# A fused depthwise convolution and block transform: the group variance on ScalarE, the per-image kernel computation in other slots, four buffers for the first statistics

## What was changed

- `LEAD` is 60 pairs instead of 56. The statistics of these first pairs are loaded into four buffers (the two `xs` and, before the first store needs them, the two `ot`); later ones use the two `xs` as before.
- The two products for the means become one product with eight columns; VectorE adds the two channels' columns while it reads PSUM (`moments`, a reduction in place of a copy).
- The squared mean, the difference (with a relu as its floor) and the root are taken by ScalarE, in `deviation`; VectorE's three small operations for them are gone, and epsilon is added by the root's bias and in `scale_and_bias`.
- The parts of `mlp` sit in slots 1, 2, 3, 4, 6, 8, 9 and 10 instead of 4 to 10. VectorE's parts come behind `moments` and the second `rows_out`; those that read no PSUM bank come behind `scale_and_bias`, and before the patches of the next duo.
- In the first image, 18 instead of 24 pairs' statistics stand among the parts, and the rest of the now 28 behind the first patches.

```diff
--- before.py
+++ after.py
@@ -31,15 +31,14 @@
 KQ = PART2 + NQ
 KG = 112
 OFF = 4
-LEAD = PS + 24
+LEAD = PS + 28
 CHUNK = 8
 
-PE_MLP = {5: (1,), 6: (2,), 10: (7,)}
-ACT_MLP = {6: (2,), 7: (4,), 8: (5,)}
-DVE_MLP = {4: (0,), 7: (4,), 8: (5,), 9: (6,)}
-DVE_BANK_MLP = {5: (1,), 6: (2,), 10: (7,)}
-DVE_LATE_MLP = {6: (3,)}
-POOL_MLP = {6: (3,), 7: (5,)}
+PE_MLP = {2: (1,), 3: (2,), 10: (7,)}
+ACT_MLP = {3: (2,), 6: (4,), 8: (5,)}
+DVE_MLP = {1: (0,), 4: (3,), 6: (4,), 8: (5,), 9: (6,)}
+DVE_BANK_MLP = {2: (1,), 3: (2,), 10: (7,)}
+POOL_MLP = {4: (3,), 6: (5,)}
 STAGE_A = {20: 0, 21: 1, 22: 2, 23: 3, 24: 4, 25: 5, 26: 6}
 HALO_AT = 3
 HALO_ROWS = [[(-3, -2), (-1, None)], [(16, 17), (18, None)]]
@@ -174,8 +173,11 @@
         logits, sig, kmean = (sb(n, [NQ, C]) for n in ("logits", "sig", "kmean"))
         mom = [sb(f"mom{i}", [P, 2, 2, 2]) for i in range(2)]
         gmom = [sb(f"gmom{i}", [P, 2, 2]) for i in range(2)]
-        nmsq, evar, var1, std1, r0, vr, vrr, sc, bias = ([sb(f"{n}{i}", [P, 2]) for i in range(2)] for n in
-                                                         ("nmsq", "evar", "var1", "std1", "r0", "vr", "vrr", "sc", "bias"))
+        msq, var, std1, r0, vr, vrr, sc, bias = ([sb(f"{n}{i}", [P, 2]) for i in range(2)] for n in
+                                                 ("msq", "var", "std1", "r0", "vr", "vrr", "sc", "bias"))
+        eps = sb("eps", [P, 1])
+        early = [xs[0], xs[1], ot[0], ot[1]]
+        EARLY = LEAD // 2
         w2s = wm[1][:, :, :].rearrange("p c s -> p (c s)")[0:HID, 0:C * NQ]
 
         ps_conv = [psum(f"ps_conv{i}", [P, 2, NB]) for i in range(2)]
...
@@ -292,12 +294,18 @@
         NX, NHALO, NEDGE, NOUT = 4, 8, 9, 4
         PARAMS = 4
         CONSTS = 6 + 1
-        SETS = 13
+        SETS = 14
 
         block = ctx.enter_context(nc.Block())
 
         @block.sync
         def _(sp):
+            def load_early(m):
+                if m > 3:
+                    sp.wait_ge(stat_read, n(2 * m - 7))
+                sp.dma_start(early[m % 4][:, :, :], x_pair[2 * m:2 * m + 2, :, :].rearrange("d (p r) w -> p d (r w)", r=4))\
+                  .then_inc(early_in[m % 4], 16)
+
             def load_stat(m, par):
                 sp.wait_ge(stat_read, n(2 * m - 3))
                 sp.dma_start(xs[par][:, :, :],
@@ -324,11 +332,9 @@
                 if halo and par:
                     load_edges(sp, d // 2 + 2, hpar)
 
-            for m in range(2):
-                sp.dma_start(xs[m][:, :, :], x_pair[2 * m:2 * m + 2, :, :].rearrange("d (p r) w -> p d (r w)", r=4))\
-                  .then_inc(stat_in[m], 16)
-            for m in range(2, LEAD // 2 + 1):
-                load_stat(m, m % 2)
+            for m in range(EARLY):
+                load_early(m)
+            load_stat(EARLY, 0)
 
             stat_end = DUOS - LEAD // 2 - 1
             for d in range(DUOS + 2):
...
@@ -497,12 +504,11 @@
             def group_moments(e, b, parts):
                 pe.wait_ge(sq_done, n(2 * e + 1))
                 if e > 0:
-                    pe.wait_ge(gmom_read, e)
+                    pe.wait_ge(bias_ready, e)
                 for part in parts:
                     mlp(b, part)
-                for ch in range(2):
-                    last = pe.matmul(ps_small[:, 0:4], avg[:, :], mom[e % 2][:, :, :, ch], start=(ch == 0), stop=(ch == 1))
-                last.then_inc(gmom_product, 1)
+                pe.matmul(ps_small[:, 0:8], avg[:, :], mom[e % 2][:, :, :, :].rearrange("p s u c -> p (s u c)"),
+                          start=True, stop=True).then_inc(gmom_product, 1)
 
             def transform(i, buf):
                 pe.wait_ge(v_ready, cn(i, 1))
@@ -618,9 +624,17 @@
                                                 bias=c0[:, at:at + 1], accum_out=sums[:, 1, k % 2, ch:ch + 1])
                 last.then_inc(sq_done, 1)
 
-            def sqrt(e):
-                act.wait_ge(var1_ready, e + 1)
-                nc.scalar.activation(std1[e % 2][:, :], var1[e % 2][:, :], ACT.Sqrt).then_inc(std1_ready, 1)
+            def deviation(e):
+                par = e % 2
+                act.wait_ge(gmom_read, e + 1)
+                nc.scalar.activation(msq[par][:, :], gmom[par][:, 0, :], ACT.Square).then_inc(msq_done, 1)
+                act.wait_ge(msq_done, e + 1)
+                for u in range(2):
+                    last = nc.scalar.activation(var[par][:, u:u + 1], msq[par][:, u:u + 1], ACT.Relu,
+                                                bias=gmom[par][:, 1, u:u + 1], scale=-1.0)
+                last.then_inc(var_done, 1)
+                act.wait_ge(var_done, e + 1)
+                nc.scalar.activation(std1[par][:, :], var[par][:, :], ACT.Sqrt, bias=eps[:, 0:1]).then_inc(std1_ready, 1)
 
             def quantize(i):
                 u, par = i % 2, i // 2 % 2
@@ -646,9 +660,7 @@
                 read_conv(b, k, 1)
                 if k % 2 == 0:
                     if i > 1:
-                        sqrt(i // 2 - 1)
-                    if ahead and 2 in ACT_MLP.get(k // 2, ()):
-                        mlp(b + 1, 2)
+                        deviation(i // 2 - 1)
                     square_conv(b, k)
                 if i > 1:
                     quantize(i - 2)
@@ -656,8 +668,7 @@
                     square_conv(b, k)
                     if ahead:
                         for part in ACT_MLP.get(k // 2, ()):
-                            if part > 2:
-                                mlp(b + 1, part)
+                            mlp(b + 1, part)
 
             act.dma_start(w2s, w2).then_inc(params_in, 16)
             act.dma_start(cols[:, :], c_cols).then_inc(consts_in, 16)
...
@@ -713,10 +724,15 @@
                 return link
 
             def stats(j):
-                par = j // 2 % 2
-                dve.wait_ge(stat_in[par], j // 4 * 16 + 16)
+                m = j // 2
+                if m < EARLY:
+                    src = early[m % 4]
+                    dve.wait_ge(early_in[m % 4], m // 4 * 16 + 16)
+                else:
+                    src = xs[m % 2]
+                    dve.wait_ge(stat_in[m % 2], (m - EARLY) // 2 * 16 + 16)
                 for hf in range(2):
-                    last = v_.bn_stats(st[:, j % PS, hf, :], xs[par][:, j % 2, 512 * hf:512 * (hf + 1)])
+                    last = v_.bn_stats(st[:, j % PS, hf, :], src[:, j % 2, 512 * hf:512 * (hf + 1)])
                 last.then_inc(stat_read, 1)
 
             by_unit = prod[:, :].rearrange("q (h c) -> q h c", c=C)
@@ -812,27 +828,20 @@
                 v_.transpose(s1[par][:, 0:NCB:NCB - 1, :],
                              eh[k // 2 % 2][:, u, :, :, :].rearrange("p e r c -> p e (r c)")).then_inc(s_ready, 1)
 
-            def variance(e):
-                par = e % 2
+            def moments(e):
                 dve.wait_ge(gmom_product, n(e))
-                v_.tensor_copy(gmom[par][:, :, :], ps_small[:, 0:4].rearrange("p (s u) -> p s u", s=2)).then_inc(gmom_read, 1)
-                mean, second = gmom[par][:, 0, :], gmom[par][:, 1, :]
-                dve.wait_ge(gmom_read, e + 1)
-                v_.scalar_tensor_tensor(nmsq[par][:, :], mean, -1.0, mean, ALU.mult, ALU.mult).then_inc(nmsq_done, 1)
-                dve.wait_ge(nmsq_done, e + 1)
-                v_.scalar_tensor_tensor(evar[par][:, :], nmsq[par][:, :], EPS, second, ALU.add, ALU.add).then_inc(evar_done, 1)
-                dve.wait_ge(evar_done, e + 1)
-                v_.tensor_scalar(var1[par][:, :], evar[par][:, :], EPS, None, ALU.max).then_inc(var1_ready, 1)
+                v_.tensor_reduce(gmom[e % 2][:, :, :], ps_small[:, 0:8].rearrange("p (s u c) -> p s u c", s=2, c=2),
+                                 AX.X, ALU.add).then_inc(gmom_read, 1)
 
             def scale_and_bias(e):
                 par = e % 2
                 dve.wait_ge(std1_ready, e + 1)
                 v_.reciprocal(r0[par][:, :], std1[par][:, :]).then_inc(r0_done, 1)
                 dve.wait_ge(r0_done, e + 1)
-                v_.scalar_tensor_tensor(vr[par][:, :], var1[par][:, :], -0.5, r0[par][:, :], ALU.mult, ALU.mult)\
+                v_.scalar_tensor_tensor(vr[par][:, :], var[par][:, :], EPS, r0[par][:, :], ALU.add, ALU.mult)\
                   .then_inc(vr_done, 1)
                 dve.wait_ge(vr_done, e + 1)
-                v_.scalar_tensor_tensor(vrr[par][:, :], vr[par][:, :], 1.0, r0[par][:, :], ALU.mult, ALU.mult)\
+                v_.scalar_tensor_tensor(vrr[par][:, :], vr[par][:, :], -0.5, r0[par][:, :], ALU.mult, ALU.mult)\
                   .then_inc(vrr_done, 1)
                 dve.wait_ge(vrr_done, e + 1)
                 v_.scalar_tensor_tensor(sc[par][:, :], vrr[par][:, :], 1.5, r0[par][:, :], ALU.add, ALU.mult)\
@@ -852,11 +861,6 @@
 
             def step(e):
                 b, h, i = e // DS, e % DS, 2 * e
-                parts = DVE_MLP.get(h, ()) if b < B - 1 else ()
-                bank_parts = DVE_BANK_MLP.get(h, ()) if b < B - 1 else ()
```

(38 more changed lines are left out.)

## The computation

```python
def _gn(v, G=32, eps=1e-5):
    B_, C_, H_, W_ = v.shape
    g = v.reshape(B_, G, C_ // G, H_, W_)
    m = jnp.mean(g, axis=(2, 3, 4), keepdims=True)
    s = jnp.var(g, axis=(2, 3, 4), keepdims=True)
    return ((g - m) / jnp.sqrt(s + eps)).reshape(v.shape)

def _L0_conv_ref(x, w1, b1, w2, b2):          # 7x7, depthwise, kernels computed from the input
    pooled = jnp.mean(x, axis=(2, 3))
    hdn = jax.nn.gelu(pooled @ w1 + b1, approximate=False)
    weights = jax.nn.sigmoid(hdn @ w2 + b2).reshape(b * c, 1, K, K)
    xp = jnp.pad(x, ((0, 0), (0, 0), (PAD, PAD), (PAD, PAD)), mode='reflect')
    out = jax.lax.conv_general_dilated(xp.reshape(1, b * c, h + 2 * PAD, w + 2 * PAD), weights, ...,
                                       feature_group_count=b * c)
    return out.reshape(b, c, h, w)

def _L1_conv_ref(x, q_table, is_encoder):     # 8x8 block transform, divided by q, rounded, clipped
    X = jnp.einsum('ij,ncpjqk,lk->ncpiql', D, xb, D)
    X = jnp.clip(jnp.round(X / q), -128, 127)
    return X.reshape(N, C, H, W)

x = x + _L0_conv_ref(_gn(x), w1, b1, w2, b2)  # x: (16, 64, 256, 256) float32
x = x + _L1_conv_ref(_gn(x), q_table, 1)
```

## Where the time went without the edit

| What | Value |
|---|---|
| Time, median of 3 runs | 3833.09 us (3832.82 to 3833.3) |
| Time of the profiled execution | 3831.27 us, span 3829.3 us |
| Mean granted TensorE clock | 0.976 of full speed |
| Busy: PE / DVE / ACT / POOL | 91% / 86% / 65% / 66% of the span |
| Main DMA queue's packets | 87.2% of 16 engines' span |
| ACT L630, scaling to int8 | 512 x 1208 ns |
| POOL L379, L381, L382, casts to float | 512 x 610, 609 and 610 ns |
| POOL L384, the add | 512 x 2360 ns |
| POOL L366 to L374, eight edge copies of a duo | 1.2 us (2023.41 to 2024.60 us in the timeline) |
| DVE L851, the rows transposed for the store | 512 x 1234 ns |
| First patches (DVE L805) start | at 136.83 us |
| DMA share from 0 to 40, 40 to 80 and 80 to 100 us | 0.83, 0.92, 0.95 |

### Its profile

The page is one execution under the profiler, slowest core; times in us unless marked ns, Lnnn a source line. Parts: engine busy times, 40 slices in busy tenths (PEclk is TensorE's granted clock), DMA queues, the critical chain, the costliest instruction groups (busy, mean ns, idle before and its releaser), DMA issues.

```text
span 3829.3 us, 60461 instructions
## 1 busy us (share of the span) xinstructions
PE 3474.6 (91%) x18048; PEld 1365.5 (36%) x18048; DVE 3291.1 (86%) x6389; ACT 2481.4 (65%) x5664; POOL 2521.0 (66%) x4146
## 2 busy tenths in 40 slices
PE   1689999899999989999998999989999899999997
PEld 1333333333333333333333333333333333333332
DVE  5789889888998989989898998989979898896786
ACT  0467676676766667676676766667666676766665
POOL 0367666676666667766676666766666676666776
PEclk9999999999999999999999999999999999999998
DMA  9789989898998989999898998989989898996775
GB/s 264 229 229 260 249 233 261 228 259 238 251 254 230 271 227 250 259 235 257 230 261 238 253 257 225 267 233 249 257 234 256 227 266 239 250 236 158 190 182 135
DMA packets 324844, 912.15 MB, mean 238 GB/s; under 512 B 59782, under 2 KB 96646, under 8 KB 324503
## 3 DMA queue, kind: packets, MB, share of 16 engines
q1 hardware_dynamic: 318260, 902.52, 87.2%
q10 hardware_dynamic: 6259, 5.77, 0.7%
HBM read 639.63 MB, written 268.44 MB: 237 GB/s over the span
## 4 chain that ended last, share of the span: by engine, by line
PE 43%; DVE 31%; POOL 10%; DMA 5%; issue 4%; SPq 3%; ACT 3%; POOLq 0%; ACTq 0%
PE ps_conv L486 23%; DVE ot L851 7%; PE ps_x L513 6%; PE ps_conv L491 6%; DMA xs<-in_x 5%; DVE st L719 4%; POOL v L384 4%; PE ps_gen L460 4%; DVE nmsq L821 3%; DVE s L805 3%; DVE s L811 2%; DVE var L825 2%; ACT xq L630 2%; PE ps_gen L448 2%; PE ps_small L504 2%
## 5 line engine op out<-in xcount | busy, mean ns | idle before, releaser
L486 PE MATMUL ps_conv<-s,wm 128*128 128x512 f32 x4096 | 1941.9, 618 | 29.2 <-DVE s L812 26.4
L384 POOL TENSOR_TENSOR v<-v,xf 128x1024 f32<-128x1024 f32 x512 | 1208.5, 2360 | 41.4
L486 PEld LDWEIGHTS ps_conv<-s,wm 128*128 128x128 f32 x4096 | 758.2, 195 | 1094.5 <-issue 917.5
L609 ACT ACTIVATE v<-ps_conv,c 128x512 f32<-128x512 f32 x1024 | 703.4, 687 | 640.5 <-PE ps_conv L491 513.2
L379 POOL CAST xf<-xq 128x512 f32<-128x512 int8 x512 | 312.3, 610 | 1068.9 <-ACT xq L630 1068.5
L513 PE MATMUL ps_x<-v,dct 64*64 64x512 f32 x4096 | 578.3, 635 | 153.1 <-ACT xq L630 151.6
L630 ACT ACTIVATE xq<-ps_x,bias,sc 128x1024 int8<-128x1024 f32 x512 | 618.4, 1208 | 148.2 <-DVE bias L841 136.5
L719 DVE BATCH_NORM_STATS2 st<-xs 128x6 f32<-128x512 f32 x1024 | 638.6, 667 | 69.3 <-DMA xs<-in_x 68.7
L617 ACT ACTIVATE squares<-ps_conv,c 128x512 bf16<-128x512 f32 x1024 | 692.5, 687 | 0.0
L851 DVE STREAM_TRANSPOSE ot<-v 128x1024 f32<-128x1024 f32 x512 | 632.0, 1234 | 42.4 <-POOL v L384 42.1
L805 DVE STREAM_TRANSPOSE s<-xt 128x992 f32<-128x992 f32 x512 | 611.2, 1194 | 19.3 <-PE ps_conv L491 17.5
(11 more groups left out here) (116 smaller groups left out, 2495.5 us busy)
## 6 DMA issues: line engine op xcount, KB each, us to landing
xs<-in_x SPq DMA_DIRECT2D x256, 1024.0 KB, 8.4
out<-ot SPq DMA_DIRECT2D x1024, 256.0 KB, 6.2
xt<-in_x SPq DMA_DIRECT2D x1016, 256.0 KB, 4.8
ht<-in_x SPq DMA_DIRECT2D x504, 120.0 KB, 8.5
ht<-in_x SPq DMA_DIRECT2D x504, 60.0 KB, 8.6
ht<-in_x SPq DMA_DIRECT2D x756, 4.0 KB
ht<-in_x SPq DMA_DIRECT2D x378, 8.0 KB
xt<-in_x ACTq DMA_DIRECT2D x8, 256.0 KB, 7.7
```

What stands on the lines that cost most here:

```text
L384: nc.gpsimd.tensor_tensor(v[i % 4][:, :, :], v[i % 4][:, :, :], xf[:, :, :], ALU.add)\
L486: pe.matmul(to, w[:, c + ch, P * s:P * (s + 1)], s0[par][:, s:NCB + s, lane], start=(s == 0), stop=False, skip_group_check=True)
L609: nc.scalar.activation(v[k % 4][:, ch, :], ps_conv[k % 2][:, ch, :], ACT.Identity, bias=c0[:, at:at + 1], accum_out=sums[:, 0, k % 2, ch:c ...
```

## Timing with the edit

New time over old: 0.9512, so faster.

The changed kernel takes 3645.8 us (median of 4 runs, 3645.44 to 3646.94) against 3833.2 us: a ratio of 0.9512, interval 0.9495 to 0.9528, or 187 us less.

A forecast was written before the change was run, and what follows sets the result against it. No single engine was taken as the limit: TensorE busy 91%, about 13.5 us per duo, beside a loop of 13.1 to 13.3. Savings 65 + 100 + 10 = 175 us gave 3658 us, range 3590 to 3765.

The forecast's parts named there:

- three terms of the sum: 65 us from one product for the means, 100 from TensorE's wait for scaled values, 10 from moving the kernel-computation parts.
- The step on the parts: VectorE's kernel-computation parts set behind the scales, GpSimd's products given whole slots: their stops leave the loop, 10 us less.
- The step on TensorE's product: On TensorE, one product for two halves a group of 134.6 us: 65 us less.
- a loop of 13.1 to 13.3 us: Scaling, casts, add, edge copies, casts and add again, rows out and scale chain per duo, beside TensorE's 13.5 us.
- The step on VectorE's variance: 384 us leave VectorE, 1.5 per duo; TensorE's 153 us wait for scaled values loses 90 to 110, summed as 100.
- The hold: VectorE's variance operations, some held up to 2 us while GpSimd adds, ahead of the scales GpSimd waits for.
- The step on the prologue: Ahead of the steady part, near its DMA limit: two loads more and fuller queues cancel, 0 us.
- The two conditions under which less would come back: TensorE's clock falls with fewer pauses, or the DMA, at 87%, begins to delay statistics; no size given.
- The strongest way to the other side: ScalarE's relu loads a table twice per duo, 512 loads; half hidden +330 us, about 3990 us; chance of slower 0.04.

## Afterwards

### Why the prediction was right in size and wrong in its terms

The forecast was 3658 us, 175 less than before; the kernel took 3645.8 us, 187 less. Direction and size came out, but of the three terms of the sum one was far too large and one far too small, and they cancelled: that the sum was near was luck.

- **The main cause.** A loop sets the slot of a duo (two pairs): ScalarE scales, GpSimd casts and adds twice, VectorE writes the rows out and makes the next bias. Whatever VectorE does ahead of the bias while GpSimd waits for it adds to this loop, and whatever it does behind the bias mostly does not. The change moves the parts of the kernel computation behind the bias and into slots where no input is still being made, and takes the variance off VectorE. With the parts alone put back in their old slots and order, the kernel took 3794.8 us, 149 more. With the variance alone put back on VectorE it took 3716.8 us, 71 more. Between the first and the last bias the whole change gave 177 us: with the old slots the rest of the change, the variance on ScalarE in it, is worth only 19 us; with the new ones the variance alone is worth 79 us. So 60 us come only with both. In the old long slots VectorE stood for GpSimd's products whether the variance was its work or not: the longest took 18.15 us with it and 18.60 without. That this loop sets the slots is shown for the changed kernel, by GpSimd's work taken out of it (below). For the kernel before it is argued from its waits and from the two kernels with one part put back: no run took GpSimd's work out there, and its chain that ended last goes 43% through TensorE.
- **The step on the parts failed (setting them behind the scales and in whole slots for GpSimd's products: "I count 10").** It was the largest term and I had made it the smallest: the old slots and places cost 149 us. The trace before showed it: VectorE stood 65.9 and 79.0 us before its two reductions of GpSimd's products, three operations of 0.2 to 0.3 us were held to a mean of 1.2 to 2.2 us, and the slots with parts were up to 18.15 us long beside quiet ones of 13.6. I had taken one average slot of 14.37 us and not the slots one by one. Those slots exceeded quiet ones by 12.9 us per image and now by 4.2. With the new slots kept but VectorE's parts ahead of the means, the kernel took 76 to 84 us more, and small operations were held there again to a mean of up to 2.0 us. So about half of this term is the order; the rest is left for the new slots, together with ScalarE's place for its first part and the longer lead, which were not tried one by one.
- **The step on TensorE's product (one for two, put at 65 us) failed.** The product did become 57 us shorter in the records, and with two products put back the time was the same (3644.1 us); all that the trace shows of it is some 6 us, in three slots of each image. I had counted TensorE's busy time as if it set the slot, though I had set beside it a loop of 13.1 to 13.3 us. The quiet slots now measure 13.36 us, so the loop was sized well and should have been given the sum. With seven of GpSimd's eight edge copies left out, which takes 1.01 us of its work per duo and spoils the image borders, the kernel took 3514.6 us and the quiet slots fell to about 12.5 us. TensorE's records fill two such slots in both kernels: 26.66 of 26.72 us, and 24.99 of 24.99 us. The Trainium skill, "Perfetto Trace Analysis", section "Identifying the Most-Contended Engine", says that the busy share of matmuls is not a good measure of how close TensorE is to its limit, because they are pipelined. These windows agree in so far as a share of nearly 100% left 0.86 us of each slot to be had.
- **The step on VectorE's variance (100 us, read from TensorE's wait for scaled values) was right in kind and not in size.** The variance alone was worth 71 us of the time with the new slots. 384 us of work left VectorE, and TensorE's wait for scaled values fell by 104 us (153.1 to 49.0), as forecast (90 to 110). But that wait is where the loop shows on TensorE, and the parts move it as well: with the old slots it was 184.6 us even without the variance on VectorE. It was not the variance's own share. ScalarE's operations came to 0.21 and twice 0.29 us, near the 0.2 forecast, and the root from 0.20 to 0.30; they fall in VectorE's wait.
- **The hold was read rightly, and it reaches further than the add.** With the variance back on VectorE, an operation on two columns lasted 2.27 us until GpSimd's product ended, in a slot of 15.76 us. The Trainium skill, "SBUF — State Buffer", section "Who interferes with whom", says that a VectorE instruction with two SBUF inputs contends with a GpSimd instruction that reads SBUF, and one in a two-port mode contends with GpSimd too; whoever issues first keeps the shared ports for its whole instruction. The trace agrees: the three operations of the variance are held, to means of 1025, 433 and 748 ns, and the statistics are not (667 and 664 ns on average before and after), nor are the row transposes (1234 and 1237).
- **The step on the prologue (0 us) was near, its reason was not.** The first bias comes 9 us earlier. With two buffers instead of four it comes 14 us later than with four, so the buffers paid more than the two loads cost. The loads were not near their limit: through four buffers the first 40 us moved 358 GB/s, before 267.
- **The two conditions under which less would come back did not occur.** The mean granted clock was 0.988, before 0.976, and VectorE's wait for the statistics' loads fell from 69 to 30 us.
- **The strongest way to the other side did not occur.** The relu brought no table load: 31 on the root's line before and after, 39.8 us in all, where the forecast's rival had 512 more. The Trainium skill, "ScalarE: Activation LUTs", section "Table sets: the hidden batching unit", says that relu stands in every set, and the trace agrees.

What stays open: how the 79 us of the variance divide between held operations and the operations' own time behind the end of the add (48 of them lie in the two slots of an image that follow GpSimd's products). What sets the slots once they are at 12.5 us is open too. A variance on VectorE behind the row transpose was not tried.

### What to carry to other kernels

Where engines pass work round in a loop, put side work behind the instruction that the waiting engine needs, and in a slot whose inputs are already there: the same parts cost 4.2 instead of 12.9 us per image, with the variance off VectorE. List the slots one by one before pricing a change, for an average hides the few long ones, and do not price a busy engine's saving unless its work lies in the loop. Small operations ahead of a wait can be held by another engine's long one, and then take the time of that.

### What the runs showed of the hardware

- VectorE operations on 128x2 elements that take 0.16 us took up to 2.80 us with the variance on VectorE (2.33 us in the kernel before). In the slot looked at, two of them, of 1.46 and 2.27 us, ended 0.02 and 0.03 us after the GpSimd instruction that ran beside them.
- A root on ScalarE took 204 ns with a constant for its bias and 296 ns with a tile of epsilons, for the same 128x2 elements.
- The first loads of the statistics, through four buffers, moved 358 GB/s in the first 40 us, against 267 before. But the issue of one broadcast parameter load on ScalarE's queue lasted 57.88 us instead of 9.51 with two buffers, so TensorE's first product began at 72.5 us, where with two buffers it began at 34.8 and in the kernel before at 34.9. The lines are ScalarE's queue with four buffers, then with two:

```profile
2.58 57.88 ACTq L677 DMA_DIRECT2D w1b<-in_L_conv_w  x1
```

```profile
2.58 9.51 ACTq L679 DMA_DIRECT2D w1b<-in_L_conv_w  x1
```

The statistics of the first image were read by 52.2 us, before at 79.2, but the parts that follow began at 84.9 us, before at 81.1; what the buffers gained came later, where the statistics between the parts no longer waited for their loads.
